# Pooling the moments of two layer norms: one logarithm and one PSUM copy for the pair, and three reordered steps, in a block-diagonal graph-attention kernel

**Profiler page.** The page is one execution under the profiler, slowest core; times in us unless marked ns, Lnnn a source line. Parts: engine busy times, 40 slices in busy tenths (PEclk is TensorE's granted clock), DMA queues, the critical chain, the costliest instruction groups (busy, mean ns, idle before and its releaser), DMA issues. The chain is left out here.

```text
span 188.4 us, 4529 instructions
## 1 busy us (share of the span) xinstructions
PE 168.9 (90%) x1009; PEld 127.0 (67%) x1009; DVE 163.2 (87%) x1007; ACT 161.4 (86%) x619; POOL 139.7 (74%) x236
## 2 busy tenths in 40 slices
PE   2859899999999999999999999999999999999400
PEld 1345677778777777777877777877777777777200
DVE  1485479999999999999999999999999999877780
ACT  2355799999999999999999999999999999988621
POOL 4233566688888888888988888888888888984633
PEclk9978999999999999999999999999999999999955
DMA  4889996778777657667665666676735111131113
GB/s 109 217 199 213 207 221 174 187 221 217 210 214 196 193 158 208 188 165 192 169 171 168 189 189 186 197 195 186 207 117 167 56 56 36 37 100 61 56 56 111
DMA packets 70075, 30.12 MB, mean 160 GB/s; under 512 B 20000, under 2 KB 70048, under 8 KB 70048
## 3 DMA queue, kind: packets, MB, share of 16 engines
q1 hardware_dynamic: 68480, 29.31, 59.3%
q10 hardware_dynamic: 1568, 0.53, 1.2%
HBM read 21.43 MB, written 8.39 MB: 158 GB/s over the span
## 5 line engine op out<-in xcount | busy, mean ns | idle before, releaser
L243 POOL TENSOR_SCALAR o<-r,rstd,nmr 128x128 f32<-128x128 f32 x96 | 41.9, 452 | 7.8 <-DVE nmr L353 7.7
L614 PEld LDWEIGHTS sx_ps<-pT,x 128*128 128x128 f32 x256 | 34.2, 195 | 15.9 <-issue 15.8
L235 POOL TENSOR_TENSOR u<-x,b_bc 128x512 f32<-128x512 f32 x32 | 40.8, 1276 | 0.0
L229 POOL TENSOR_TENSOR score<-score,smax 128x256 f32<-128x256 f32 x32 | 19.6, 612 | 25.8 <-DVE smax L298 25.8
L639 PE MATMUL z_ps<-W3c,y 128*128 128x128 f32 x256 | 37.0, 288 | 1.7 <-ACT y L515 1.7
L361 DVE SCALAR_TENSOR_TENSOR z_ps<-z_ps,rstd,g_bc 128x128 f32<-128x128 f32 x128 | 36.2, 351 | 0.2
L523 ACT ACTIVATE sq_junk<-z_ps 128x128 f32<-128x128 f32 x128 | 33.6, 276 | 1.9 <-PE z_ps L639 1.6
L614 PE MATMUL sx_ps<-pT,x 128*128 128x128 f32 x256 | 34.7, 280 | 0.5 <-ACT pT L496 0.5
L639 PEld LDWEIGHTS z_ps<-W3c,y 128*128 128x128 f32 x256 | 31.0, 191 | 6.1 <-ACT y L515 1.8
L633 PEld LDWEIGHTS z_ps<-Wc,sx 128*128 128x128 f32 x256 | 33.6, 192 | 1.5 <-issue 0.3
L289 DVE CUSTOM_DVE_ANT_0 e_junk<-xe,own_ps 128x128 f32<-128x128 f32 x128 | 32.9, 280 | 1.1 <-DMA xe<-in_x 1.1
(11 more groups left out here) (65 smaller groups left out, 238.7 us busy)
## 6 DMA issues: line engine op xcount, KB each, us to landing
x<-in_x SPq DMA_DIRECT2D x32, 256.0 KB, 3.2
out<-o SPq DMA_DIRECT2D x32, 256.0 KB, 3.2
xe<-in_x SPq DMA_DIRECT2D x63, 128.0 KB, 3.4
adj<-in_adj SPq DMA_DIRECT2D x64, 64.0 KB, 2.9
W_sb<-in_L_gnn_W ACTq DMA_DIRECT2D x3, 64.0 KB, 3.2
xe<-in_x ACTq DMA_DIRECT2D x1, 128.0 KB, 3.0
W_sb<-in_L_gnn_W SPq DMA_DIRECT2D x1, 64.0 KB, 1.9
b_bc<-in_L_gnn_b ACTq DMA_DIRECT2D x1, 64.0 KB, 4.2
```

The costliest lines, as they stand in the source:

```text
L235: pool.tensor_tensor(u[g % 4][:, :, :], xt[g % RING][:, :, :], each_tile(b_bc), ALU.add).then_inc(u_made, 1)
L243: last = pool.tensor_scalar(o[g % RING][:, s, :], r[g % RING][:, s, :], rstd[(g + 1) % RING][:, 1, s:s + 1], nmr[g % RING][:, s:s + 1], op ...
L614: last = T.matmul(sx_ps[:, s * P:(s + 1) * P], xt[g % RING][:, s, :], pT[g % 2][:, s, :, :].rearrange("p t i -> p (t i)"), start=True, sto ...
```

**Starting point.**

- time, median of 3 runs (lowest to highest): 190.47 us (190.04 to 191.26)
- profiled execution: its time, its span: 190.18 us, 188.4 us
- busy share of the span: PE, DVE, ACT, POOL: 90%, 87%, 86%, 74%
- 100 to 120 us: busy us of PE, DVE, ACT, POOL: 20.00, 19.53, 19.43, 17.07
- 100 to 120 us: granted TensorE clock, DMA share: 1.00, 0.66
- starts of ACT L515 in two groups that follow one another: 100.08 us, 105.10 us
- starts of DVE L333 in the same two groups: 100.09 us, 105.11 us
- 150 to 170 us: busy us of PE, DVE, ACT, POOL: 20.00, 17.62, 19.00, 17.73

**Reference program.**

```python
Wh = h @ W                                        # h is x, in blocks of 64 rows
e = leaky(Whc @ a, 0.2)
scores = softmax(blocks * e[..., :, None], axis=-1)
out = einsum('bcij,bcjf->bcif', scores, Whc)
y = leaky(out @ W1 + b1, 0.01)
y = leaky(y @ W2 + b2, 0.01)
y = y @ W3 + b3
z = y + out
z = (z - mean(z)) / sqrt(var(z) + 1e-5) * ln_g + ln_b     # first norm
result = layernorm(x + z)                                 # second norm
```

**Change tried.** The variances of the first norm (written by ScalarE) and the mean and variance of the second (written by VectorE) now go to one SBUF tile `moments` of 16 columns per buffer, set to zero at the start. One logarithm with a bias of epsilon reads both variances; before, there were two, and VectorE added epsilon for the second. One copy of 16 columns to PSUM, placed later, takes the place of the copy of 4 columns and of that addition. On VectorE the first Newton instruction goes behind one `e_sums` and `inverses`, and the second behind one more `e_sums`. On GpSimd `scores` goes ahead of `normalised`. On TensorE the bias product goes from ahead of `z_of_sx` to ahead of `z_of_y2`, one group earlier in the loop.

```diff
--- before.py
+++ after.py
@@ -86,8 +86,8 @@
         y1 = [sb(f"y1_{i}", [P, ROWS]) for i in range(2)]
         y2 = [sb(f"y2_{i}", [P, ROWS]) for i in range(2)]
         sq_junk = sb("sq_junk", [P, TG, F])
-        var1 = [sb(f"var1_{i}", [P, TG]) for i in range(2)]
-        var2 = [sb(f"var2_{i}", [P, TG]) for i in range(2)]
+
+        moments = [sb(f"moments{i}", [P, 2, TG, 2]) for i in range(2)]
         lnv, y0 = ([sb(f"{n}{i}", [P, 2, TG]) for i in range(2)] for n in ("lnv", "y0_"))
         rstd = [sb(f"rstd{i}", [P, 2, TG]) for i in range(RING)]
         nmr = [sb(f"nmr{i}", [P, TG]) for i in range(RING)]
@@ -127,8 +127,7 @@
         transposed, pT_made = sem("transposed"), sem("pT_made")
         sx_done, sx_made, l1_done, y1_made = sem("sx_done"), sem("sx_made"), sem("l1_done"), sem("y1_made")
         l2_done, y2_made, z_done = sem("l2_done"), sem("y2_made"), sem("z_done")
-        var1_made, var1_copied, ln1_made = sem("var1_made"), sem("var1_copied"), sem("ln1_made")
-        var2_made, ln2_made = sem("var2_made"), sem("ln2_made")
+        var1_made, moments_copied, ln_made = sem("var1_made"), sem("moments_copied"), sem("ln_made")
         y0_made, half_made, corr_made, rstd_made = sem("y0_made"), sem("half_made"), sem("corr_made"), sem("rstd_made")
         nmr_made = sem("nmr_made")
         t_made, u_made, r_made, stats_made, mv_made = sem("t_made"), sem("u_made"), sem("r_made"), sem("stats_made"), sem("mv_made")
@@ -208,6 +207,7 @@
             pool.memset(b3_rows[:, :], 0.0).then_inc(const_made, 1)
             pool.memset(eps[:, :], EPS).then_inc(const_made, 1)
             for i in range(2):
+                pool.memset(moments[i][:, :, :, :], 0.0).then_inc(const_made, 1)
                 pool.memset(pT[i][:, :, :, :], 0.0).then_inc(const_made, 1)
 
             def probabilities(g):
@@ -252,8 +252,8 @@
             scores(3)
             shifted_scores(3)
             for n in range(1, LAST):
+                scores(n + 3)
                 normalised(n - 4)
-                scores(n + 3)
                 shifted_scores(n + 3)
                 if n == 1:
                     pool.wait_ge(b_loaded, 32)
@@ -276,7 +276,7 @@
                 then(V.tensor_scalar(wmean[:, j:j + 1], wmean[:, j:j + 1], 1.0 / F, None, op0=ALU.mult))
                 V.tensor_scalar(dst[:, :], src[:, :], wmean[:, j:j + 1], None, op0=ALU.subtract).then_inc(made, 1)
 
-            dve.wait_ge(const_made, 8)
+            dve.wait_ge(const_made, 10)
             dve.wait_ge(wa_loaded, 32)
             V.tensor_scalar(a_wide[:, :], ones_f[:, :], a_sb[:, 0:1], None, op0=ALU.mult).then_inc(a_wide_made, 1)
             dve.wait_ge(W_turned, 1)
@@ -310,16 +310,12 @@
                     V.reciprocal(pinv[g % 2][:, :], psum_[g % 2][:, :]).then_inc(inv_made, 1)
 
 
-            def first_variance(g):
-                if real(g):
-                    wait(dve, var1_made, g)
-                    V.tensor_copy(stat(g, 1)[:, 0, :], var1[g % 2][:, :]).then_inc(var1_copied, 1)
-
-            def second_variance(g):
-                if real(g):
-                    wait(dve, mv_made, g, 2)
-                    V.tensor_scalar(var2[g % 2][:, :], stat(g + 1, 1)[:, 1, :], EPS, None,
-                                    op0=ALU.add).then_inc(var2_made, 1)
+            def moments_copy(g):
+                if real(g) or real(g - 1):
+                    wait(dve, var1_made, min(g, GROUPS - 1))
+                    wait(dve, mv_made, g - 1, 2)
+                    V.tensor_copy(stat_ps[g % 2], moments[g % 2][:, :, :, :].rearrange("p k s j -> p (k s j)")
+                                  ).then_inc(moments_copied, 1)
 
             def norms(g):
                 return slice(0 if real(g) else 1, 2 if real(g - 1) else 1)
@@ -328,8 +324,7 @@
                 if real(g) or real(g - 1):
                     k = norms(g)
                     wait(dve, y0_made, g)
-                    wait(dve, var1_copied, min(g, GROUPS - 1))
-                    wait(dve, mv_made, g - 1, 2)
+                    wait(dve, moments_copied, g)
                     V.scalar_tensor_tensor(pair(half_ps[g % 2])[:, k, :], stat(g, 1)[:, k, :], EPS,
                                            y0[g % 2][:, k, :], op0=ALU.add, op1=ALU.mult).then_inc(half_made, 1)
 
@@ -383,7 +378,7 @@
                 if real(g):
                     wait_half(dve, stats_made, g, half)
                     for s in range(2 * half, 2 * half + 2):
-                        last = V.bn_aggr(stat_ps[(g + 1) % 2][:, 2 * (TG + s):2 * (TG + s) + 2], stats[g % 2][:, s, :])
+                        last = V.bn_aggr(moments[(g + 1) % 2][:, 1, s, :], stats[g % 2][:, s, :])
                     last.then_inc(mv_made, 1)
 
             def third_bias_parts():
@@ -426,15 +421,14 @@
             e_half(4, 0)
             e_half(4, 1)
             for n in range(1, LAST):
-                first_variance(n - 1)
-                second_variance(n - 2)
                 maxima(n + 3)
                 exp_sums(n + 2)
-                newton_1(n - 1)
+                moments_copy(n - 1)
                 e_sums(n + 4, 0)
                 inverses(n + 2)
+                newton_1(n - 1)
+                e_sums(n + 4, 1)
                 newton_2(n - 1)
-                e_sums(n + 4, 1)
                 e_sums(n + 4, 2)
                 newton_3(n - 1)
                 e_sums(n + 4, 3)
@@ -460,7 +454,7 @@
             act.dma_start(b3_bc[:, :], everywhere(b3)).then_inc(b3_loaded, 16)
             for dst, src in ((W3_sb, W3), (W2_sb, W2), (b1_sb, column(b1)), (b2_sb, column(b2))):
                 act.dma_start(dst[:, :], src[:, :]).then_inc(w_loaded, 16)
-            act.wait_ge(const_made, 8)
+            act.wait_ge(const_made, 10)
 
             def third_weights():
                 S.activation(W3_copy[:, :], W3_sb[:, :], ACT.Identity, accum_out=W3_sum[:, 0:1]).then_inc(W3_summed, 1)
@@ -518,27 +512,23 @@
             def squares(g):
                 if real(g):
                     wait(act, z_done, g)
-                    wait(act, var1_copied, g - 2)
+                    wait(act, moments_copied, g - 2)
                     for s in range(TG):
                         last = S.activation(sq_junk[:, s, :], z_ps[g % 3][:, s, :], ACT.Square, scale=F ** -0.5,
-                                            accum_out=var1[g % 2][:, s:s + 1])
+                                            accum_out=moments[g % 2][:, 0, s, 1:2])
                     last.then_inc(var1_made, 1)
 
-            def first_log(g):
-                if real(g):
-                    wait(act, var1_made, g)
-                    S.activation(lnv[g % 2][:, 0, :], var1[g % 2][:, :], ACT.Ln, bias=eps[:, 0:1]).then_inc(ln1_made, 1)
-
-            def second_log(g):
-                if real(g):
-                    wait(act, var2_made, g)
-                    S.activation(lnv[(g + 1) % 2][:, 1, :], var2[g % 2][:, :], ACT.Ln).then_inc(ln2_made, 1)
+            def logs(g):
+                if real(g) or real(g - 1):
+                    k = slice(0 if real(g) else 1, 2 if real(g - 1) else 1)
+                    wait(act, var1_made, min(g, GROUPS - 1))
+                    wait(act, mv_made, g - 1, 2)
+                    S.activation(lnv[g % 2][:, k, :], moments[g % 2][:, k, :, 1], ACT.Ln, bias=eps[:, 0:1]).then_inc(ln_made, 1)
 
             def root(g):
                 if real(g) or real(g - 1):
                     k = slice(0 if real(g) else 1, 2 if real(g - 1) else 1)
-                    wait(act, ln1_made, min(g, GROUPS - 1))
-                    wait(act, ln2_made, g - 1)
+                    wait(act, ln_made, g)
                     wait(act, rstd_made, g - 2)
                     S.activation(y0[g % 2][:, k, :], lnv[g % 2][:, k, :], ACT.Exp, scale=-0.5).then_inc(y0_made, 1)
 
@@ -577,8 +567,7 @@
                 squares(n - 1)
                 hidden_1(n)
                 prob_copy(n + 1)
-                first_log(n - 1)
-                second_log(n - 2)
+                logs(n - 1)
                 root(n - 1)
 
         @block.tensor
@@ -625,10 +614,13 @@
                     wait(pe, y1_made, g)
                     T.matmul(y2_ps[:, :], W2_sb[:, :], y1[g % 2][:, :], start=True, stop=True).then_inc(l2_done, 1)
 
-            def z_of_sx(g):
+            def bias_3(g):
                 if real(g):
                     wait(pe, r_made, g - 3, 2)
                     T.matmul(z_ps[g % 3][:, :, :], ones[:, :], each_tile(b3_rows), start=True, stop=False)
+
+            def z_of_sx(g):
+                if real(g):
                     for s in range(TG):
                         T.matmul(z_ps[g % 3][:, s, :], sx[g % 2][:, s * P:(s + 1) * P], Wc[:, :], start=False, stop=False)
 
@@ -650,9 +642,11 @@
             turn(1)
             pe.wait_ge(Wc_made, 1)
             pe.wait_ge(b3_made, 3)
+            bias_3(0)
             z_of_sx(0)
             layer_2(0)
             attend(1)
+            bias_3(1)
             pe.wait_ge(W3c_made, 1)
```

(1 more changed line is left out.)

**Estimate beforehand.** Two cycles of 5.02 us a group, ScalarE alone and ScalarE with TensorE, were taken to bound the kernel; ScalarE at 4.92 us remains. About 31 groups at 0.10 us give 3.1 us: 190.5 to 187.3 us, 185.0 to 189.8 in 8 of 10 cases.

**After the run.** Faster: a run takes 1.6% less time than it did.

| | before | after |
|---|---|---|
| time, median (lowest to highest) | 190.42 us (190.04 to 191.26) | 187.55 us (187.34 to 187.73) |
| ratio of the times, 95% interval | | 0.9844 (0.9816 to 0.9871) |
| profiled execution: time, span | 190.18 us, 188.4 us | 187.73 us, 185.9 us |
| 100 to 120 us: busy us of PE, DVE, ACT, POOL | 20.00, 19.53, 19.43, 17.07 | 20.00, 19.28, 19.49, 17.54 |
| 100 to 120 us: PEld busy us; granted clock | 15.36; 1.00 | 15.57; 1.00 |

The kernel became 1.6% faster. (The median of before includes one run more than the one given ahead of the prediction.)

A forecast was written before the change was run, and what follows sets the result against it.

The forecast's parts named there:

- The predicted 4.92 us a group: ScalarE's length of a group after the change, taken as the remaining limit, down from 5.02 us.
- 31 groups: Groups counted as gaining: about 31 at 0.10 us each, giving 3.1 us.
- ScalarE alone was one of the two limits: ScalarE's instructions stand end to end for 5.02 us a group, with gaps only near the logarithms, 0.47 us to the exponential.
- 0.09 us for the dropped logarithm: Logarithm to exponential on ScalarE: 0.47 us becomes 0.38 us, 0.30 us of logarithm plus 0.08 us of wait.
- the path across both engines would fall to 4.83 us: The ScalarE and TensorE cycle loses the bias product and falls to about 4.83 us, where TensorE is full by itself.
- under 0.1 us of room at the product's new place: TensorE's spare time between L614 and L639, where the bias product was to stand: under 0.1 us.
- the joint cycle of the kernel before: Cycle through ScalarE and TensorE, L515 to the next L515, put at 5.02 us, side by side with ScalarE's.
- VectorE and GpSimd had room: VectorE needs about 4.75 us a group; GpSimd, busy 17.07 us of 20, lies off both cycles.
- The last aggregate of VectorE: Slower case: the single logarithm waits for it, later steps add a wait; 5.07 us a group, 192.0 us; over 1% slower 0.06.
- VectorE's wait for the exponential: On VectorE, this wait was to be covered by an e sum; VectorE also loses one instruction of 0.08 us.
- start and drain cancel: Two more memsets at the start and a drain shorter by 0.1 us a group about cancel.

**Why the prediction was right in its total and wrong in several of its steps.**

**The main cause.** The kernel before was bound by one cycle through ScalarE and TensorE of 5.02 us a group: from the second layer's activation over the z products to the squares (1.94 us), and from there through ScalarE's instructions, two logarithms and the exponential among them, back to the next such activation (3.08 us). The change took one small logarithm out of the second part, which fell to 2.94 us. With the pooled logarithm split in two again and all the rest of the change kept, the kernel took 191.31 us instead of 187.55 us (ratio to the kernel before 1.0058, 1.0034 to 1.0083), and a group 5.06 us instead of 4.93 us. The moved bias product has a part in it, but only together with the logarithm: moved alone it changed nothing (190.47 us beside 190.22 us), while the changed kernel with the product back in its old place took 188.61 us and 4.98 us a group. So of 0.09 us a group the change without the moved product brings 0.04 us, and moving the product as well lets the other 0.05 us through. Over 29 groups of full traffic, 0.087 us each, that is 2.5 us, the difference of the two spans.

**Right: the logarithm was on the path that set the pace, and its saving is counted up to the exponential that depends on it, not as an instruction's 0.27 us.** The predicted 4.92 us a group was measured as 4.93 to 4.94 us; 187.3 us was predicted and 187.55 us measured. The small terms do not quite add up: 5.02 us less the saving of 0.09 us is 4.93 us, which over 31 groups gives 2.8 us and not 3.1 us.

**Wrong: ScalarE alone was one of the two limits, with its only gaps near the logarithms.** It waited for the z products ahead of the squares in every group of full traffic. In the kernel before they ended at 101.98 us and the squares started at 102.02 us, 0.18 us behind the start of the instruction ahead; with the z products long ready, in the first group, it was 0.09 us. In the last groups, with two of ScalarE's instructions gone from ahead of the squares, it stood idle there for 0.38 us, and the groups still came 5.02 us apart. This error did not touch the forecast, since the logarithms lie on the part of the cycle that ScalarE does end to end. It would have misled about a saving between the second layer's activation and the squares: in the changed kernel half an output tile taken off ScalarE there gained nothing (187.50 us, 4.94 us a group).

**Wrong in size: 0.09 us for the dropped logarithm.** The prediction took the 0.08 us that the exponential had stood behind the end of the second logarithm, and added it to the 0.30 us of the first. The trace after shows the exponential only 0.03 us behind the end of the pooled one (103.44 + 0.30, and a start at 103.77 us), so the stretch fell from 0.47 to 0.33 us, by 0.14 us. The other 0.05 us come from the waits: before, each logarithm had its own semaphore, and the later one was awaited by a wait instruction of its own ahead of the exponential; after, there is one, and the exponential waits for it itself. The first group of the kernel before has only the first logarithm to wait for, and there too it is 0.03 us (24.14 + 0.30, and a start at 24.47 us):

```profile
24.14 0.30 ACT L530 ACTIVATE lnv<-var,eps 128x4 f32<-128x4 f32 x1
24.47 0.21 ACT L543 ACTIVATE y<-lnv 128x4 f32<-128x4 f32 x1
```

With the pooled logarithm split in two behind one semaphore it was 0.03 us as well.

**Wrong: the path across both engines would fall to 4.83 us, with TensorE full by itself.** It named one cycle, through the second layer's activation, and the bias product does leave that one. But it lands in another that was not looked for: the first hidden layer's activation, the second layer's product, the sx products, the bias product, the z products, the squares, and the first hidden layer's activation of the next group. From start to start the trace after gives 0.76 + 0.96 + 0.89 + 0.22 + 1.09 + 1.01 = 4.93 us, the measured length of a group. The prediction had counted under 0.1 us of room at the product's new place, against 0.21 us that it needs, but did not charge the z products behind it for the rest. They start 104.90 - 104.00 = 0.90 us behind the second layer's activation instead of 0.74 us, and, as they then need not wait, take 1.05 us instead of 1.16 us. So the squares start 1.99 us behind that activation, where before it was 1.94 us, and 0.05 us of the 0.14 us were given back. The two errors have opposite signs, and their sum is the 0.09 us that was predicted; this is luck, not insight. That this cycle binds is read from the rows; the run that was to show it, without the bias product, did not isolate it, as told under what stays open. That ScalarE's own work does not bind was shown by taking half of its output tile away from it: the kernel stayed at 187.50 us and 4.94 us a group, and the time saved came up as a longer gap ahead of the squares.

**Wrong in size: the joint cycle of the kernel before was put at 5.02 us, side by side with ScalarE's.** This is the cycle from the second layer's activation through TensorE's z, first layer, bias, sx and second layer products back to that activation. With one logarithm and the bias product in its old place it sets the pace, and it takes 4.98 us. In the kernel before it had 0.04 us to spare, which lay hidden in the 1.10 us from the second layer's product to its activation (1.06 us once the activation really waits for it).

**Right: VectorE and GpSimd had room.** With their old orders put back the changed kernel took 187.38 us. The last aggregate of VectorE, which the prediction feared for, ends long before the logarithm. VectorE's timeline after, with ScalarE's logarithm starting at 103.44 us:

```profile
102.60 0.24 DVE L381 BATCH_NORM_AGGREGATE moments<-stats 128x2 f32<-128x6 f32 x2
```

VectorE's wait for the exponential was not covered by the one e sum put in front of it, as the prediction had it; it is 0.18 us a group, but it costs nothing, as it is VectorE's slack:

```profile
104.01 0.17 DVE L328 SCALAR_TENSOR_TENSOR own_ps<-own_ps,y 128x8 f32<-128x8 f32 x1 [0.18 <-ACT y L533]
```

**Roughly right: start and drain cancel.** 0.33 us were lost up to the first exponential and 0.30 us gained behind the last full group, of which three groups of the drain give 0.10, 0.06 and 0.10 us. The prediction counted 31 groups of full traffic; there are 29. What the 0.33 us at the start are was not settled: the first exponential comes at 24.47 us before and 24.80 us after, but at 23.97 us in the kernel with half an output tile moved, and at 25.37 us without the bias product.

**What stays open.** Without the bias product, which takes 0.21 us out of the new cycle, a group still took 4.94 us (187.95 us in all). There the z products wait for the second layer's activation, and the squares come 2.00 us behind it. That kernel had kept the wait that belonged to the bias product, so two semaphores were awaited ahead of the first z product, the last of them by a wait instruction of its own, and its weights began to load 0.11 us behind the end of the activation instead of 0.05 us. With the 1.94 us to the squares of the kernel before and the 2.94 us from them of the changed kernel, this path would take 4.88 us, 0.05 us less than the new cycle. That is an estimate; no run took the wait out, so what the moved bias product still costs was not measured.

**What to carry to other kernels.**

When an engine's instructions stand end to end, look at what the other engines' paths would allow before counting a saving: here 0.14 us came off ScalarE, one path let 0.04 us of it through, and with one 0.21 us product moved the next let 0.09 us through. Instructions that stand end to end can still hide a wait: compare the distance from start to start with that of a group in which the operand was long ready (0.18 against 0.09 us ahead of the squares). A product moved out of one cycle between engines lands in another, so write down every cycle that passes through its new place, from start to start, before calling the place free. An instruction's wait behind its predecessor (0.08 us in one kernel, 0.03 us in the next) is not a constant to be carried over: look at how many semaphores are awaited ahead of it. And when a product is left out as an experiment, its wait has to go with it or be charged for.

**What the runs showed of the hardware.**

ScalarE's logarithm with the bias read from a tile took 0.30 us, on 4 columns as on 8, and 0.19 us on 4 columns without one. The Trainium skill, "ScalarE: Activation LUTs", section "What ACT_TABLE_LOAD costs", gives 280 ns plus 0.833 ns a column with such an operand and 186 ns without; the trace agrees within 0.02 us. The second of two logarithms with the bias added 0.19 us to the stretch up to the exponential (0.52 against 0.33 us).

A wait was longer where the semaphore that came last was awaited by a wait instruction of its own, put ahead because another semaphore was awaited too. ScalarE's exponential started 0.08 us behind the end of the last logarithm where each of two logarithms had its own semaphore, and 0.03 us behind it where one semaphore stood for them, be it for one logarithm or for two. The first weight load of the z products started 0.11 us behind the end of the activation in the kernel that awaited a second semaphore there (the one without the bias product), and 0.05 us behind it in the kernel after.

When TensorE's products had to wait for their operand, their first one ran longer: the eight z products took 1.16 us in the kernel before, where they waited for the activation, and 1.05 us after, where they followed the bias product and had not to wait; the same shows in the two products of the second layer, 1.02 us before and 1.13 us after, where they now wait for the first layer's activation. This 0.1 us is part of those two handovers, at a granted clock of 1.00 in these stretches. In the kernel without the bias product, which had the longer wait, the eight z products took 1.13 us.
